# Four looked-up couples of fields instead of five, with the first eight gathers paced by the one-hot matrices

### What does this kernel compute?

```python
# dense_ctx (2048, 16), ids (2048, 40), 40 tables (1000 to 125000 rows, 64) f32, param (64, 780, 64)
e = jnp.stack([tbl_0[ids[:, 0]], ..., tbl_39[ids[:, 39]]], axis=1)     # (2048, 40, 64)
p, q = e[:, rowidx], e[:, colidx]                                      # the 780 pairs i < j
z = jnp.einsum('bie,fie,bif->bi', p, param, q)                         # (2048, 780)
h = jnp.concatenate([z, dense_ctx], axis=1)
h = jnp.maximum(h @ W_top1 + b_top1, 0.0)                              # 796 -> 512
h = jnp.maximum(h @ W_top2 + b_top2, 0.0)                              # 512 -> 256
y = h @ W_top3                                                         # (2048, 1)
```

### What was edited?

Couple 4 is gathered instead of looked up, so there are 32 one-hot matrices and 64 gathers instead of 40 and 60. After each of the first eight gathers GpSimd waits for four more one-hot matrices instead of doing an addition. Four loads of w instead of six are issued without a wait. ScalarE's queue loads row_of ahead of the first looked-up ids. The distance AHEAD, from a gather to the couple whose turn releases it, stays at 5.

```diff
--- before.py
+++ after.py
@@ -21,19 +21,19 @@
 SLOTS = 16
 UNITS_PER_GROUP = 4 * SLOTS
 
-LOOKED_COUPLES = [0, 1, 2, 3, 4]
+LOOKED_COUPLES = [0, 1, 2, 3]
 LOOKED_ROWS, SLICE_ROWS, SPREAD_ROWS = 1000, 125, 112
 SLICES = LOOKED_ROWS // SLICE_ROWS
 
 ONEHOTS = 16
 T_SLOTS, W_RING, PROD_RING = 3, 10, 4
-EAGER_LOADS = 6
+EAGER_LOADS = 4
 TOWER_AT = 20
 WARM_UP = 5
 
 AHEAD = 5
 
-SPACE = 240
+ONEHOTS_PER_GATHER, SPACE = 4, 240
 
 EARLY_LEAD, LATE_FROM = 1, 11
 LEAD = 2
@@ -98,6 +98,7 @@
     WCOLS = UNITS_PER_BATCH * 2 * E
     ORDER = plan_fields(table_rows)
     LOOKED = [k for k in range(FIELDS) if k // 2 in LOOKED_COUPLES]
+    EARLY_GATHERS = len(LOOKED_COUPLES) * SLICES // ONEHOTS_PER_GATHER
     GATHERED_COUPLES = [F for F in range(COUPLES) if F not in LOOKED_COUPLES]
 
     ids_in = dram("ids", (P, BLOCKS, FIELDS), I32)
@@ -171,8 +172,6 @@
             if F not in LOOKED_COUPLES:
                 return turn[:, :]
             bank, slot = divmod(LOOKED_COUPLES.index(F), 2)
-            if bank == 2:
-                return turn[:, :]
             return T_slot(1 + slot)[:, UNIT * bank:UNIT * bank + B]
 
         ids_loaded = sem("ids_loaded")
@@ -261,15 +260,19 @@
                             in_offset=bass.IndirectOffsetOnAxis(ap=idx[:, c, ORDER[f]:ORDER[f] + 1], axis=0),
                         ).then_inc(gathered[n], 16)
                         k = 2 * BLOCKS * n + 2 * c + x
-                        if k:
-                            pool.wait_ge(spaced, k)
+                        if k < EARLY_GATHERS:
+
+                            pool.wait_ge(onehot_made, ONEHOTS_PER_GATHER * (k + 1))
+                            continue
+                        if k > EARLY_GATHERS:
+                            pool.wait_ge(spaced, k - EARLY_GATHERS)
                         pool.tensor_tensor(space[:, 1, :], space[:, 0, :], space[:, 0, :], ALU.add
                                            ).then_inc(spaced, 1)
 
         @block.scalar
         def _(act):
+            act.dma_start(row_of[:, :], row_of_in).then_inc(row_of_loaded, 16)
             load_looked_ids(act, 0)
-            act.dma_start(row_of[:, :], row_of_in).then_inc(row_of_loaded, 16)
             act.dma_start(consts[:, :], consts_in).then_inc(consts_loaded, 16)
             act.dma_start(ctx_t[:, :], ctx_in).then_inc(ctx_loaded, 16)
 
@@ -371,8 +374,9 @@
                     return
                 if n == 0:
                     pe.wait_ge(consts_loaded, 16)
-
-                pe.wait_ge(p_ready, of_kind[n - 1] + 1 if n else len(LOOKED_COUPLES))
+                else:
+
+                    pe.wait_ge(p_ready, of_kind[n - 1] + 1)
                 pe.wait_ge(gathered[n], 16 * 2 * BLOCKS)
                 for c in range(BLOCKS):
                     mm = pe.transpose(turn[:, P * c:P * (c + 1)],
@@ -388,7 +392,7 @@
                     pe.wait_ge(prod_ready, h - T_SLOTS + 1)
                 if h == 1:
 
-                    pe.wait_ge(p_ready, 4)
+                    pe.wait_ge(p_ready, len(LOOKED_COUPLES))
                 if h == 0 or NEEDS[h] > NEEDS[h - 1]:
                     pe.wait_ge(p_ready, NEEDS[h] + 1)
                 for v, tiles in enumerate(units_of(h)):
```

### What did one profiled run look like?

One profiled execution on the slowest core, in us unless ns is written; L12 is line 12 of the kernel. 1 busy time (PEld: TensorE's weight loads), 2 busy tenths in 40 slices (PEclk: granted clock), 3 DMA queues, 4 the chain that ended last, 5 costly groups with the idle time before them and its releaser, 6 DMA issues.

```text
span 202.7 us, 4067 instructions; the slowest of 8 cores (198.0 to 202.7 us)
## 1 busy us (share of the span) xinstructions
PE 191.4 (94%) x1494; PEld 117.4 (58%) x1494; DVE 140.8 (69%) x141; ACT 14.3 (7%) x34; POOL 95.4 (47%) x125
## 2 busy tenths in 40 slices
PE   6269999979999999999999999999999999999995
PEld 5047446635665555566555556666555566668582
DVE  0099999957877778877777897878788978880000
ACT  2000000100000000010000000010000100010032
POOL 0699899889888888899888000000000000000000
PEclk9958999999999999999999999999999999999999
DMA  3899960214397676574345432323331000000000
GB/s 47 203 180 270 265 229 17 63 39 116 23 334 226 172 212 178 186 232 156 89 126 126 110 101 64 97 80 83 99 107 52 2 3 0 2 3 0 0 0 3
DMA packets 13148, 21.76 MB, mean 107 GB/s; under 512 B 2709, under 2 KB 2854, under 8 KB 13128
## 3 DMA queue, kind: packets, MB, share of 16 engines
q1 hardware_dynamic: 10758, 19.13, 32.7%
q0 software_dynamic: 1920, 1.97, 5.3%
q10 hardware_dynamic: 450, 0.40, 1.4%
HBM read 21.48 MB, written 0.00 MB: 106 GB/s over the span
## 4 chain that ended last, share of the span: by engine, by line
PE 89%; DMA 4%; another core or an unknown queue 3%; SPq 1%; ACT 1%; issue 1%; ACTq 0%
PE T L402 46%; PE z L416 21%; PE T L366 9%; PE T L441 6%; DMA looked_tables<-tbl 4%; PE turn L378 3%; PE turn L366 2%; PE T L470 2%; PE z L423 1%; SPq L230 1%; PE T L476 1%; ACT pT L282 0%; PE z L428 0%; ACT h L309 0%
## 5 line engine op out<-in xcount | busy, mean ns | idle before, releaser
L349 DVE TENSOR_TENSOR prod<-T,pT 128x1024 f32<-128x1024 f32 x100 | 116.1, 1218 | 31.8 <-PE T L402 22.6
L402 PE MATMUL T<-pT,w 64*128 64x256 f32 x800 | 97.8, 389 | 1.2 <-ACT pT L282 1.2
L402 PEld LDWEIGHTS T<-pT,w 64*128 64x128 f32 x800 | 74.3, 186 | 29.5 <-issue 23.7
L259 POOL DMA_INDIRECT stage<-tbl,idx x60 | 57.6, 961 | 14.7 <-POOL space L266 9.0
L416 PE MATMUL z<-prod,consts_sb 128*32 128x512 f32 x384 | 46.2, 598 | 0.0
L266 POOL TENSOR_TENSOR space<-space 128x240 f32<-128x240 f32 x60 | 37.2, 620 | 1.1
L324 DVE TENSOR_SCALAR onehot<-looked_ids_sb,row_of_sb 125x512 f32<-125x512 int32 x40 | 24.5, 689 | 8.8 <-DMA row_of_sb<-row_of 8.8
L366 PE MATMUL T<-onehot,looked_tables 125*64 125x256 f32 x128 | 18.3, 426 | 6.2 <-DMA looked_tables<-tbl 5.8
L416 PEld LDWEIGHTS z<-prod,consts_sb 128*32 128x32 f32 x384 | 10.0, 109 | 22.3 <-issue 22.3
L366 PEld LDWEIGHTS T<-onehot,looked_tables 125*64 125x64 f32 x128 | 10.0, 152 | 14.8 <-issue 13.5
L282 ACT COPY pT<-turn 128x256 f32<-128x256 f32 x16 | 6.0, 372 | 104.5 <-PE turn L378 70.3
(11 more groups left out here) (19 smaller groups left out, 13.0 us busy)
## 6 DMA issues: line engine op xcount, KB each, us to landing
w<-param SPq DMA_DIRECT2D x50, 256.0 KB
looked_tables<-tbl SPq DMA_DIRECT2D x10, 224.0 KB
w_sb<-w SPq DMA_DIRECT2D x7, 256.0 KB, 3.6
looked_ids_sb<-looked_ids SPq DMA_DIRECT2D x4, 256.0 KB
stage<-tbl,idx POOLq DMA_INDIRECT x60
w_sb<-w SPq DMA_DIRECT2D x1, 512.0 KB
looked_tables<-tbl SPq DMA_DIRECT2D x10, 26.0 KB
looked_ids_sb<-looked_ids ACTq DMA_DIRECT2D x1, 256.0 KB, 6.3
```

The source lines that it names most:

```text
L259: pool.indirect_dma_start(out=stage[:, n, c, x, :], out_offset=None, in_=tables[f][:, :], in_offset=bass.IndirectOffsetOnAxis(ap=idx[:, c, ...
L349: dve.tensor_tensor(prod[:, b % PROD_RING, half, :, :, :], T_slot(h).rearrange("p (t v n) -> p t v n", t=2, v=UNITS_PER_HALF), couples_of( ...
L402: mm = pe.matmul(T_slot(h)[:, UNIT * t + B * v:UNIT * t + B * (v + 1)], w[rows, b % W_RING, cols], pT[rows, couple, :], start=True, stop=True)
```

### How fast was the old version?

| | before |
|---|---|
| time, median of 3 runs | 202.85 us (202.7 to 202.87) |
| the profiled execution | 204.29 us; span of its slowest core 202.7 us (cores 198.0 to 202.7) |
| PE busy | 191.4 us, 94% |
| VectorE (DVE) busy | 140.8 us, 69% |
| GpSimd (POOL) busy | 95.4 us, 47% |
| one-hot matrices (L324, DVE), 40 | 24.5 us |
| look-ups (L366, PE), T and turn | 18.3 and 3.7 us |
| gathers (L259, POOL), 60 | 57.6 us |
| additions between them (L266, POOL), 60 | 37.2 us |

### Did it help?

Change in run time: +2.2%.

| | before | after |
|---|---|---|
| time, median | 202.86 us (202.7 to 202.89, 4 runs) | 207.81 us (206.55 to 228.55, 4 runs) |
| ratio | | 1.0225, 95% interval 1.0173 to 1.0277 |
| spans of the eight cores, profiled | 198.0 to 202.7 us | 201.7 to 205.0 us |
| 40 / 32 one-hot matrices, mean of one | 689 ns | 482 ns |
| PE busy | 191.4 us | 187.6 us |

What follows compares the result with a forecast made beforehand. The prediction took the kernel to be bound by TensorE, working without a gap once the pipeline is full: 202.85 - 5.4 us allowed by the gathers = 197.5, plus half a microsecond for batch 9's weight load = 198.0 us, range 195.5 to 201.5.

Steps and rivals of the forecast that it cites:

- The failed step: the landing: Couple 11's last gather, issued at 62.3 us, lands by 65.9, bounded by the 3.6 us of a 256 KB load.
- The forecast's own sum: Ninth gather at 22.5 us, then 23 gathers at 1.73 us to couple 11's last: 62.3, with landing 65.9.
- the load of batch 9: Weight load now waiting for couple 9's turn, two halves before its use: half a microsecond added.
- Which couple binds: Couple 11, ready at 65.9 us against its turn at 71.27 before, lets the gathers allow 5.4 of 9 us.
- The ninth gather: With the new spacing it goes out at 22.5 us, at the end of the one-hot matrices; before, 21.31.
- One-hot matrices: On VectorE, 32 at 0.45 us each from about 8.5 us, done by 23, without GpSimd's additions in the way.
- Products: On TensorE they start near 28 us, 6.5 us sooner, up to 9 with the fifth look-up gone.
- what starts earlier ends earlier, TensorE has no gap behind it: TensorE works without a gap once the pipeline is full, so the 5.4 us gained reaches the kernel's end.
- The rival named: One-hot matrices stay at 0.61 us, ninth gather waits until 30, couple 11 ready at 73.4: 205.0 us; slower given 0.08.

Runs made afterwards that it cites:

- six loads: The changed kernel with six loads of w issued without a wait instead of four; 202.88 us, ratio to before 1.0022.

### Why was the prediction wrong?

The forecast was 198.0 us, range 195.5 to 201.5; the kernel took 207.8.

- **The main cause.** The turn of couple 9 (the transpose on TensorE that follows its gathers) releases nine loads of w at once (batches 9 to 17), because the change makes batch 9 wait for it; couple 10's gathers, each couple's now four places further back, are then just going out. Ten loads and eight gathers share the DMA engines, a gather lands 5.2 us after its issue in the middle, couple 10's last 7.4 us, and TensorE stands still for 5.16 us on core 4 (4.3 to 5.2 on five of the eight cores). With the loads of w alone held back so that no more than three go together, that last gather lands in 2.6 us and the kernel took 202.3 us, 0.995 of the kernel before; with only the additions put back, so that the first gathers go out early again, 201.6 us (0.998); with both 198.9 us (0.978).
- **The failed step: the landing.** The forecast bounded the landing of a couple's last gather by the 3.6 us of a 256 KB load in the kernel before. Those loads were issued from 67 us on, where the DMA engines had a mean share of 0.63. In the burst, at a share of 0.88 to 1.02, a load of the same size took 7.7 us and couple 10's last gather 7.4. The forecast's own sum, taken for couple 10 instead of 11, is 22.5 + 19 x 1.73 + 3.6 = 59.0 us; core 4 turned it at 64.76. Of those 5.8 us the landing is 3.8 and the late ninth gather 1.8. The forecast did see that the load of batch 9 now waits for couple 9, but priced it as 0.5 us for TensorE alone (it waited 0.3 us there on core 4) and not as a burst that the gathers must pass. The kernel before had such a burst too, with the DMA engines full from 56 to 64 us on core 3, but its gathers went out so early that nobody waited (couple 11's last at 55.0 us, its turn at 71.27).
- **The skill on this.** The Trainium skill, in "DMA: Bandwidth & Descriptors", section "Queues, rings and completion order", says that each DMA engine takes turns between the queues that have work, a packet at a time. The landings are in line with it: gathers slow down beside another queue's loads, 5.2 us beside ten of them against 3.0 beside six.
- **Which couple binds.** The forecast tested couple 11 only. Couple 10, at whose gathers the burst arrives, was the one. It also took couple 11's turn before, 71.27 us, from the slowest core of the profile; on the other seven it stood at 66.6 to 69.3, so the forecast's 65.9 left them 0.7 to 3.4 us to gain and not 5.4.
- **The half clock, not priced at all.** After standing idle for 5.16 us, TensorE on core 4 did the next stretch in part at 1.2 GHz (granted clock 0.50 from 64 to 70 us), and 6.1 us of work took 8.7. With filler matmuls put into the wait the clock stayed up, couple 11's turn followed couple 10's by 6.0 us in place of 8.7, and that core ended 2.4 us earlier, though couple 10's turn came no sooner.
- **The ninth gather.** Put at 22.5 us, it went out at 22.2 to 27.3 over the cores. Two things hold it. Without any long call it left at 22.2 to 23.7 (cores 0, 5 and 6), since each of the first eight gathers waits for one-hot matrices; with the additions in place of that wait it left at 18.4 to 19.1. And on the other five cores single gather calls took 4.1 to 7.95 us. On cores 4 and 7 these ended 0.1 us after VectorE's run of one-hot matrices, as did a call of 2.86 us on core 2; on cores 1, 2 and 3 they ended elsewhere. With the additions put back between the gathers no call took over 1.10 us. The forecast took them for a cost to VectorE only; without them the gathers stood still at times.
- **The skill on this.** The Trainium skill, in "SBUF — State Buffer", section "SBUF: two separate sides", describes a port pair that VectorE and GpSimd lock against each other, and GpSimd shut out of writing DMA descriptors while VectorE runs operations of the kind that takes both ports. The calls that ended 0.1 us after VectorE's run (cores 2, 4 and 7) agree with it; those that ended 0.8 us after one (cores 1 and 3) or in the middle of one (core 2) do not show it. The kernel before ran one-hot matrices without a gap as well, with no call over 1.10 us; there the additions stood between the calls. Why they help is not shown.
- **What held.** One-hot matrices were expected at 0.45 us and came every 0.41 us (3.26 us for 8, though the record of one lasts 0.48). Products were expected from 28 us; they came at 27.0 to 28.9 on five cores, 31.1 on core 3, and 32.6 and 36.7 on cores 2 and 1 (next section but one). Later gathers follow each other by 1.73 us. The step "what starts earlier ends earlier, TensorE has no gap behind it" holds too: from couple 11's turn to the end it is 131.4 us before and 131.5 after. That the kernel with loads paced and additions back takes 198.9 us, near the forecast of 198.0, is luck: its gathers go out early, so nothing there waits for them, and its one-hot matrices run at 0.80 us.
- **The rival named** (205.0 us: one-hot matrices stay at 0.61 us each, hold the ninth gather back to 30 us and make couple 11 late) was right that gathers would be late and had the wrong reason. The matrices became faster, and couple 10's gathers were late in landing.
- **What stays open.** On cores 1 and 2 of the changed kernel the gather waits were smaller, yet they ended at 204.5 and 204.3 us, since their last look-ups ran slow (next section but one). How much of the measured 207.8 us is due to this in the runs that were not profiled, no trace tells. The row_of load that now goes ahead of the looked-up ids was not tried alone.

### What carries over to other kernels?

When the release of a load is tied to a later event, count what else it lets go: loads that were held one behind the other in the same queue go out together, and the transfer that is needed next lands in that burst. Check each couple, tile or batch for its own slack, from last issue to first use, and take the landing time from a stretch as busy as the one it will land in. An instruction that looks like padding may be what keeps another engine's calls short; and a stall of TensorE of several us is to be priced with the half clock behind it (1.6 to 3.0 us here after waits of 4.3 to 5.2).

### What did the runs show of the hardware that I had not expected?

- Matmul records can look on time while the work is slow. On core 1 of the changed kernel the records end the look-ups at 25.4 us at a granted clock of 1.0, but the semaphore events of the last look-ups are 1.5 us apart, where they are 0.43 apart otherwise, and run to 35.05. Products there begin at 36.7 us. The piece of core 1's chain, and ScalarE's copy that waited for the last look-up:

```profile
28.25 7.50 issue
```

```profile
35.12 0.37 ACT L285 COPY pT<-T 128x256 f32<-128x256 f32 x1 [10.10 <-remote]
```

- Core 2 did the same to 30.95 us, and so did core 6 of the kernel with fillers (1.43 us apart), with 6.4 us of waiting that nothing explains and an end at 210.1. The kernels with paced loads or with the additions back showed no such stretch in their profiled runs; with six loads core 3 had a short one (its first product came at 30.7 us, the others' at 27.3 to 29.0). That is no proof that the additions prevent it, as the paced kernel lacks them too; and in four of that kernel's ten runs, none of them profiled, a single core ended 1.8 to 3.9 us after all others at its usual clock (at most 1.5 us in the 24 runs of the kernel before beside them). What starts it stays open.
- A mean of one gather call hides a great deal: 1041 ns over 64 calls on core 3, with one call of 4.80 us; on core 1 the longest took 7.95 us and the middle one 0.96.
